# Attention heads divided one step later, their high halves written two steps later, in a fused attention and routing stage

### What does this kernel compute?

```python
numer = jnp.einsum('chlm,chmd->chld', q_phi, S)
denom = jnp.maximum(jnp.einsum('chlm,chm->chl', q_phi, sum_k), EPS)
out_heads = numer / denom[..., None]
out = out_heads.transpose(0, 2, 1, 3).reshape(C, L, E)
return out @ w_out.T
...
x = x + _layernorm(attention(_layernorm(x)))
x = x + _layernorm(ffn(_layernorm(x)))     # scores, top 4 of 32 experts, shared expert
```

### What does the change do?

The division moves from step A + 2 to A + 3 behind the start of its tile (A is 4), the high halves from A + 2 to A + 4, and within their step from behind the copy of the turned values and the split to ahead of them, right behind the step's second exponential. (The step's index in the words of the change counts from the tile's first exponential.) The low halves move from A + 3 to A + 4, and everything behind them (projection, square, normalization, turning, gate, choice, placing, sending) moves one step back too. The heads get three buffers in place of two, so that the copies of a later tile's numerators need not wait. The stage has 85 steps instead of 84, of which 64 carry exponentials in both.

```diff
--- before.py
+++ after.py
@@ -786,11 +786,12 @@
         PHIS, XS = 4, 3
         NT = A * NG
         Y_SCALE = AT_SCALE * W_SCALE
-        PROJECT, SQUARE, ADD, SPLIT, TURN, COPY, GATE = 8, 9, 10, 11, 12, 13, 13
-        SCORE, CHOOSE, PLACE, WEIGH, FILL, SEND = 17, 17, 18, 18, 20, 20
+        HEADS = 3
+        PROJECT, SQUARE, ADD, SPLIT, TURN, COPY, GATE = 9, 10, 11, 12, 13, 14, 14
+        SCORE, CHOOSE, PLACE, WEIGH, FILL, SEND = 18, 18, 19, 19, 21, 21
         qT = [keep["ahead"], t.sb("qT1", [KR, H, G], F16)]
         phi = [t.sb(f"phi{r}", [P, 2, G]) for r in range(PHIS)]
-        heads = t.pair("heads", [P, EC, G])
+        heads = [t.sb(f"heads{r}", [P, EC, G]) for r in range(HEADS)]
         KP = G * EC // D
         den, dens, share = t.sb("den", [P, G]), t.sb("dens", [P, KP]), t.sb("share", [P, KP])
         spread = t.sb("spread", [P, EC, G])
@@ -994,15 +995,15 @@
             def read_numer(q):
                 n, c = q // EC, q % EC
                 act.wait_ge(numer_ready, q + 1)
-                if n >= 2:
-                    act.wait_ge(at_low_ready, n - 1)
-                nc.scalar.activation(heads[n % 2][:, c, :], numer[:], ACT.Copy).then_inc(numer_read, 1)
+                if n >= HEADS:
+                    act.wait_ge(at_low_ready, n - HEADS + 1)
+                nc.scalar.activation(heads[n % HEADS][:, c, :], numer[:], ACT.Copy).then_inc(numer_read, 1)
 
             def make_at_high(n):
                 act.wait_ge(at_ready, n + 1)
                 if n >= 2:
                     act.wait_ge(y_ready, A * (n - 1))
-                nc.scalar.activation(at_hl[n % 2][:, 0], heads[n % 2][:], ACT.Copy).then_inc(at_high_ready, 1)
+                nc.scalar.activation(at_hl[n % 2][:, 0], heads[n % HEADS][:], ACT.Copy).then_inc(at_high_ready, 1)
 
             def square(m):
                 k = m % 2
@@ -1065,13 +1066,13 @@
                     read_numer(s)
                 if s + 1 < NT:
                     make_phi(s + 1, 1)
+                n = group_at(s, A + 4)
+                if n is not None:
+                    make_at_high(n)
                 if 0 <= s - COPY < NT:
                     copy_turned(s - COPY)
                 if 0 <= s - SPLIT < NT:
                     make_high(s - SPLIT)
-                n = group_at(s, A + 2)
-                if n is not None:
-                    make_at_high(n)
                 n = group_at(s, A - 1 + ADD + 1)
                 if n is not None:
                     store_x1(n)
@@ -1118,11 +1119,11 @@
             def divide(n):
                 dve.wait_ge(spread_loaded, 16 * HPC * (n + 1))
                 dve.wait_ge(numer_read, EC * (n + 1))
-                nc.vector.tensor_tensor(heads[n % 2][:], heads[n % 2][:], spread[:], ALU.mult).then_inc(at_ready, 1)
+                nc.vector.tensor_tensor(heads[n % HEADS][:], heads[n % HEADS][:], spread[:], ALU.mult).then_inc(at_ready, 1)
 
             def make_at_low(n):
                 dve.wait_ge(at_high_ready, n + 1)
-                nc.vector.tensor_tensor(at_hl[n % 2][:, 1], heads[n % 2][:], at_hl[n % 2][:, 0],
+                nc.vector.tensor_tensor(at_hl[n % 2][:, 1], heads[n % HEADS][:], at_hl[n % 2][:, 0],
                                         ALU.subtract).then_inc(at_low_ready, 1)
 
             def add(m):
@@ -1222,10 +1223,10 @@
                 if 0 <= s - ADD < NT:
                     measure_x1(s - ADD)
                     aggregate(s - ADD)
-                n = group_at(s, A + 2)
+                n = group_at(s, A + 3)
                 if n is not None:
                     divide(n)
-                n = group_at(s, A + 3)
+                n = group_at(s, A + 4)
                 if n is not None:
                     make_at_low(n)
                 n = group_at(s, CHOOSE)
```

### What does the profiler show before the change?

One profiled execution on the slowest core, in us unless ns is written; L12 is line 12 of the kernel. 1 busy time (PEld: TensorE's weight loads), 2 busy tenths in 40 slices (PEclk: granted clock), 3 DMA queues, 4 the chain that ended last, 5 costly groups with the idle time before them and its releaser, 6 DMA issues.

```text
span 2138.2 us, 33516 instructions
## 1 busy us (share of the span) xinstructions
PE 1843.4 (86%) x12976; PEld 892.7 (42%) x12976; DVE 1183.8 (55%) x2055; ACT 1071.0 (50%) x1371; POOL 756.9 (35%) x716
## 2 busy tenths in 40 slices
PE   8899999999988999699789888635998999987785
PEld 6444444444436888133233333322444444443231
DVE  7676766666650000156778878762444444445786
ACT  5555554545524666566566666412444444432443
POOL 0000000000000000013578787875677777761110
PEclk9999999999998999899899999867999999998897
DMA  6636354454527888567887785443799999987983
GB/s 231 232 124 239 132 193 178 168 203 165 178 103 209 211 212 205 120 175 188 225 221 239 220 235 183 161 183 100 169 197 221 247 241 246 205 146 241 334 288 126
DMA packets 197295, 421.92 MB, mean 197 GB/s; under 512 B 34068, under 2 KB 72340, under 8 KB 180512
## 3 DMA queue, kind: packets, MB, share of 16 engines
q1 hardware_dynamic: 91632, 239.19, 38.1%
q10 hardware_dynamic: 68640, 124.26, 16.5%
q0 software_dynamic: 36864, 56.32, 14.2%
HBM read 237.06 MB, written 193.86 MB: 202 GB/s over the span
## 4 chain that ended last, share of the span: by engine, by line
DMA 16%; PE 11%; DVE 10%; issue 9%; POOL 7%; ACT 3%; SPq 1%; POOLq 0%; DVEq 0%; ACTq 0%
DMA acc_dram<-s_y,s_slot 6%; DMA s_spread<-share_dram 5%; POOL acc_dram L1427 3%; PE s_gates L1486 2%; PE s_y L922 2%; PE s_ups L1486 2%; POOL slot_dram L1261 2%; DMA share_dram<-s_share 2%; DVE s_heads L1121 2%; PE s_ys L1501 1%; DMA s_dens<-den_dram 1%; DMA den_dram<-s_den 1%; DVE s_stats L1652 1%; DVE s_x L1675 1%; PE s_logits L891 1%
## 5 line engine op out<-in xcount | busy, mean ns | idle before, releaser
L271 PE MATMUL s_proj<-s_xT,keep_wqkv 128*128 128x512 f16 x1536 | 343.5, 380 | 0.0
L1261 POOL DMA_INDIRECT slot_dram<-keep_filled,keep_slots x256 | 274.1, 1071 | 76.2 <-issue 73.5
L1427 POOL DMA_INDIRECT acc_dram<-s_y,s_slot x128 | 204.5, 1597 | 92.7 <-issue 36.2
L271 PEld LDWEIGHTS s_proj<-s_xT,keep_wqkv 128*128 128x128 f16 x1536 | 148.2, 98 | 184.5 <-issue 14.8
L922 PE MATMUL s_y<-keep_wo,s_at_hl 128*128 128x512 f16 x768 | 197.2, 412 | 19.2 <-DVE s_x L1133 19.0
L250 PE MATMUL s_proj<-keep_wqkv,s_xT 128*128 128x512 f16 x768 | 181.4, 395 | 32.4 <-ACT s_xT L524 32.4
L1541 ACT ACTIVATE s_gate<-s_gates 128x512 f32<-128x512 f32 x96 | 57.1, 597 | 264.6 <-PE s_ups L1486 223.6
L1611 DVE SCALAR_TENSOR_TENSOR s_h<-s_gate,s_ups 128x512 f32<-128x512 f32 x96 | 65.9, 686 | 215.0 <-ACT s_gate L1541 215.0
L542 ACT ACTIVATE s_hl<-s_rot 128x1024 f16<-128x1024 f32 x64 | 67.6, 1057 | 231.3 <-DVE s_rot L413 230.5
L991 ACT ACTIVATE s_phi<-s_logits 128x1024 f32<-128x1024 f32 x128 | 131.5, 1027 | 99.2 <-PE s_logits L891 98.4
L400 DVE TENSOR_TENSOR s_by_cos<-s_proj,s_table 128x1024 f32<-128x1024 f32 x64 | 78.3, 1224 | 185.5 <-PE s_proj L271 184.4
(11 more groups left out here) (166 smaller groups left out, 3154.9 us busy)
## 6 DMA issues: line engine op xcount, KB each, us to landing
qk_dram<-s_hl ACTq DMA_DIRECT2D x32, 1024.0 KB
keep_ahead<-qk_dram SPq DMA_DIRECT2D x48, 512.0 KB
acc_dram<-s_zero SPq DMA_DIRECT2D x17, 1024.0 KB, 13.1
v_dram<-s_v ACTq DMA_DIRECT2D x16, 1056.0 KB
s_v<-v_dram SPq DMA_DIRECT2D x16, 1056.0 KB
s_x<-x_in SPq DMA_DIRECT2D x16, 1024.0 KB
xc_dram<-s_x SPq DMA_DIRECT2D x16, 1024.0 KB
s_spread<-share_dram SPq DMA_DIRECT2D x64, 256.0 KB
```

The lines of the kernel that those rows point to most:

```text
L271: mm = nc.tensor.matmul(out[:, 512 * b:512 * b + 512], left, right, start=(c == 0 and i == 0), stop=(c == EC - 1 and i == 2))
L1261: nc.gpsimd.indirect_dma_start(out=io["slot"], out_offset=bass.IndirectOffsetOnAxis(ap=slots[n % 2][:, a * K + j:a * K + j + 1], axis=0), ...
L1427: nc.gpsimd.indirect_dma_start(out=io["acc"], out_offset=bass.IndirectOffsetOnAxis(ap=slot[e % RING][:, a, 0:1], axis=0), in_=y[e % 2][:, ...
```

### How fast was the old version?

| what | value |
|---|---|
| profiled execution | 2139.98 us, span 2138.2 us |
| mean granted TensorE clock | 0.939 |
| fused stage | from about 865 us on; first exponential 867.1, last 1322.9 us; last divide 1355.4 us |
| busy, 1140 to 1200 us (60 us) | TensorE 54.11, VectorE 47.82, ScalarE 39.57, GpSimd 46.44 us; DMA share 0.81; clock 0.94 |
| first exponentials of four steps start at | 1096.31, 1102.80, 1109.30 and 1118.16 us |
| VectorE's wait for the spread shares | 67.4 us, 16 times |
| ScalarE's wait for the divided heads | 63.5 us, 14 times |

### Faster or slower?

Change in run time: -0.34%.

The changed kernel takes 2129.01 us (median of 20 runs, 2121.51 to 2134.57), the kernel before 2134.36 us (20 runs); the ratio is 0.9966, 95% interval 0.9952 to 0.9981, about 7 us less. The prediction was 2100 us, in a range from 2076 to 2124 us.

What follows compares the result with a forecast made beforehand. After the change GpSimd was to bind the fused stage at 28 us a tile: 35 us saved over 11.25 tiles, some 4 us given back by the extra step, so 2131 - 31 = 2100 us, range 2076 to 2124.

Steps and rivals of the forecast that it cites:

- what the wait was: Fused stage, one step in four: VectorE idles 3.52 us for spread shares, delaying ScalarE's next exponential, which TensorE needs.
- the spread needed another step: Fused stage: the change gives the spread one step more; next first exponential came after 8.86 us instead of 6.5.
- VectorE keeps its work: Fused stage: VectorE's work was said to stay as it was under the change; no cost was given.
- the loop: Denominators' way through memory to the division: only VectorE's 3.52 us idle time for the spread shares was counted.
- GpSimd as the next limit: Fused stage after the change: GpSimd binds at 28.0 us a tile, 22.3 us for scatters and 5.7 for the rstd.
- the steady stretch: 960 to 1310 us, 11.25 tiles: 3.1 us saved a tile, 35 us in all.
- 31.1 us a tile: Average tile before the change, 960 to 1310 us, from 45 steps of 7.78 us; four undisturbed steps take 26 us.
- The end: End of the fused stage: the extra step was to give some 4 us back.
- The rival: Fused stage: DMA queues stretch the spread, high halves hold TensorE 1.91 us a tile; about 2145 us, slower chance 0.05.
- the 1 us that was allowed for: Fused stage: high halves may hold the copy of the turned values, and so TensorE, by about 1 us a tile.

### Why was the prediction wrong?

**The main cause.** The change was to take away a wait of VectorE, and VectorE mostly waits elsewhere instead. Between 960 and 1310 us its wait for the spread shares went from 49.1 us to nothing, but its wait for the reloaded denominators rose from 2.6 to 26.0 us, for high halves from 20.8 to 30.6 us, for the rstd (a factor of the normalization, from GpSimd) from 2.7 to 9.4 us: 75.2 us in all became 66.0. ScalarE, on whose next exponential TensorE depends, was held 44.3 us by the division before and 45.0 us after by the fill, VectorE's last work on a tile's routing, which the next tile's score needs. So the twelve tiles from the fifth tile's first exponential to the last exponential took 358.7 us instead of 367.8: 9 us less, where the prediction had 35. Over all runs the kernel gained about 7 us (ratio 0.9966, 0.9952 to 0.9981).

Where the waits are taken away in the changed kernel most of the forecast gain comes: with the fill one step earlier, the high halves of the heads at the end of the step before, and the denominators' reload not held by their store, VectorE's waits were 50.5 us and the kernel took 0.9877 of the time before, 26 us less, where 31 were forecast. These three edits together bring back 19 of the 24 us that were missing. But the last of them, which divides a tile by the denominators of the tile before, gives the kernel before 9 us as well, so not all of the 19 were lost by the change.

**Right: what the wait was, and that the spread needed another step.** The prediction said that the division's wait for the spread shares held ScalarE and then TensorE, and that one more step would cover it. It did: no division between 960 and 1310 us waits any more, and in the whole stage VectorE waits 13.9 us for the spread shares, 4 times, instead of 67.4 us, 16 times.

**Wrong: "VectorE keeps its work".** This is the step that failed first. VectorE's work did stay, but its order in relation to the waits did not, and that was put at nothing. Two things came with the shift. First, the fill, in the step ahead of the inversion before, is now behind it in the same step; the score of the next tile, and with it the next exponential, waits for the fill, so that a late reload now holds ScalarE. Second, the high halves of the heads, which ScalarE writes, now stand in the middle of ScalarE's step, and VectorE reaches the low ones up to 4.2 us before they can be made. Neither has a fix that works by itself (ratios to the kernel before, where the changed kernel has 0.9966): the inversion put behind the fill gave 0.9951 and 29.4 us of wait at the division again, the fill alone one step earlier 0.9983, the high halves alone at the end of a step 0.9964. The fill earlier and the high halves at the end of a step together gave 0.9936 (0.9914 to 0.9958).

**Wrong: the loop was taken as slack.** A tile's denominators are read after the division of the tile before, stored, reloaded, inverted, stored and spread. The prediction priced only the last wait of this loop, 3.5 us, and took for granted that the rest would stay as it was. But the reload had just met its place before (2.6 us of wait in the stretch), and after the change it was issued 5.4 to 9.1 us behind the store where it had been 3.4 to 5.2 us. Why it comes later is not shown: with a 1 MB store ahead of it moved two steps later the wait rose to 40.0 us. With the reload not held by the store the changed kernel took 0.9898 of the time (0.9870 to 0.9926), the kernel before, with the same edit, 0.9958 (0.9938 to 0.9978). The change is worth 0.6% in that pair (0.9898 / 0.9958 = 0.9940) and 0.34% in the real one. That difference, some 6 us, would be the part of the loss that only the reload explains, but it is not clear of the intervals; the other 9 us that the edit brings, it brings to either kernel. Even with the reload free in both, the change gives 0.6% and not the 1.5% that was forecast, so as far as this pair shows the loop is the smaller part of the miss.

**Wrong: GpSimd as the next limit, 28.0 us a tile.** The quickest tiles of the changed kernel with scatters in them (GpSimd's indirect writes of the tokens' slots, 16 a tile) take 26.96 us from first exponential to first exponential (1135.54 to 1162.50 us). In four steps of that length, from 1144.4 to 1171.3 us, GpSimd's groups are (count, busy us, mean ns, idle us before):

```profile
L1262 POOL DMA_INDIRECT slot_dram<-keep_filled,keep_slots x15 | 17.5, 1169 | 6.2 <-issue 4.0 <-DVE keep_slots L1200 2.3
L1255 POOL TENSOR_TENSOR s_rstd<-s_rstd,s_power 128x2 f32<-128x2 f32 x4 | 2.9, 720 | 0.3
L1253 POOL TENSOR_TENSOR s_rstd<-s_mv,s_eps 128x2 f32<-128x2 f32 x4 | 1.0, 256 | 0.0
```

That is all of the four steps, 2.3 us of waiting among it, so GpSimd's own part is under 25 us. The forecast's 28.0 us was a sum of means, and these hold operations that other work had stretched: the first rstd operation took 0.673 us on average before and 0.303 after, with a median of 0.22 us in both. Other means rose, so that the same sum from the changed kernel gives 27.6 us; it is an average, and no bound that a tile must keep. The pace that resulted, 29.75 us a tile over the last nine intervals between divisions (30.3 before), is above it, with the waits named above in it.

**The sum.** The term that failed is the steady stretch: 35 us forecast, 9 measured between the two profiled executions. One part of the miss lies in its start, 31.1 us a tile. That mean holds one tile of 41.5 us (from 984.6 to 1026.1 us), in which VectorE waited 13.8 us for the spread shares while the routing of tokens began; the others took 29.1 to 31.4 us. The added step did not take that wait away: after the change the tile from 999.2 to 1043.4 us took 44.2 us, and VectorE waited 14.3 us for the reload. The end was about right, 5.5 us given back behind the last exponential where 4 were forecast. The beginning was put at nothing and gave 9 us, above all because ScalarE's wait for the first division, 8.7 us, became 2.0 us. So about half of what these two executions differ by at the last exponential comes from a place that the forecast did not look at, and that the miss is not larger is in part luck.

**The rival.** The strongest way to a slower kernel, a spread still late and TensorE held by the high halves in mid-step, did not come. TensorE waited for the copy behind them 4.8 us in the stretch, up to 0.5 us a tile, less than the 1 us that was allowed for; moving them out of mid-step took this wait away and left the time as it was (0.9964).

### What carries over to other kernels?

In a software pipeline with in-order engines, a wait that is taken away is worth no more than the engine's waits fall by in sum, here 9 us of 49, and a shift by one step moves every later operation against those that stay. Before such a shift, write down for each step what each engine does in order, and look for a producer (here the fill) that has come to stand behind an operation that waits for memory. If a wait ends a loop through memory, count the whole loop, and look at the place in it that is met with no slack. Before a mean over a stretch is taken as the pace of a tile, list the tiles one by one: one of them may hold a wait of its own, and the filling of the pipeline ahead of the stretch is a term too.

### What did the runs show of the hardware?

- A store of 32 KB in four parts and the reload that waits for it took 2.4 us from issue to issue where few other transfers were under way (the end of the stage, where the queues' mean share was 0.23 from 1288 to 1300 us), 3.4 to 5.2 us before the change, and 5.4 to 9.1 us after it, on the same queue with the same bytes; while routing began, near 1007 us, it was 16.6 us in the changed kernel. The Trainium skill, in "DMA: Bandwidth & Descriptors", section "Issuing engines are not separate DMA queues", says that transfers issued by different engines run on the same 16 DMA engines and interleave. The trace agrees in that a small store is slowed with the queues' mean share at 0.8; taking one 1 MB store out of its way did not help (VectorE's wait 40.0 us instead of 26.0), so which transfers do it in the middle of the stage is open.
- At the beginning of the stage it can be read. The changed kernel's store at 927.42 us came behind SyncE's own loads of the next tile's x and q (2.5 MB, issued from 919.40 to 921.65 us), and before any store of ScalarE. The DMA engines' mean share stayed between 0.93 and 1.07 until 933 us and was 0.08 and less from 934 us on, and the reload was issued at 936.10 us, 8.7 us behind the store. The kernel before issued this store at 933.49 us, as the share fell to 0.52, and the reload at 936.46 us, 3.0 us later: the small store had landed in both when the large loads were through.
- GpSimd's operation on 128x2 values, 0.22 us at the median, took up to 2.10 us when it met VectorE's subtraction or multiplication of two arrays of 128x2048, 11 times of 44 before the change, and ended with it within 0.06 us: before the change it began at 1121.07 us, while the low halves ran from 1120.84 to 1123.10 us.

```profile
1121.07 2.09 POOL L1252 TENSOR_TENSOR s_rstd<-s_mv,s_eps 128x2 f32<-128x2 f32 x1 [2.62 <-DVE s_mv L1144]
```

The Trainium skill, in "SBUF — State Buffer", section "Who interferes with whom", says that a tensor_tensor of VectorE with both inputs in SBUF contends with GpSimd's reads; the 2.09 us against 0.22 agree.
